# Local attention scores as 64x64 quadrant matmuls over pairs of token tiles

## The diff under test

The score products of two tiles are made together in the second tile's `wS`: sixteen products of 64x64 weights with 64 columns, each on 64 of the rows (one head of a pair) and 64 of the output partitions (one window). The even heads go to the bank of the first tile, the odd heads to that of the second; consecutive products use opposite quadrants. The first tile's `wS` now only writes its mask. Queries are kept plain in `QT`, one copy for a tile, so `QBD` and its clearing at the start go away. `wAV` now covers two tiles, with sixteen products into one bank and one copy and one subtraction of 512 columns; `wT` has four buffers where it had two. All waits follow from that, and `ORDER` and `BANKS` are new for every engine (left out below).

```diff
--- before.py
+++ after.py
@@ -33,7 +33,9 @@
 S = DEPTH * B
 U = 2 * S
 TU = NW // 2
+PU = TU // 2
 NT = U * TU
+NV = NT // 2
 JOBS = [(0, b, 0) for b in range(B)] + [(1, b, h) for b in range(B) for h in range(NQ)]
 NJ = len(JOBS)
 RB = 7
...
@@ -65,7 +67,7 @@
     "p": ("wVP", [(u, v) for u in range(U) for v in range(2)]),
     "s": ("wS", [(g,) for g in range(NT)]), "e": ("wE", [(g,) for g in range(NT)]),
     "i": ("wI", [(g,) for g in range(NT)]), "r": ("wTR", [(g,) for g in range(NT)]),
-    "v": ("wAV", [(g,) for g in range(NT)]), "w": ("wWO", [(u,) for u in range(U)]),
+    "v": ("wAV", [(g,) for g in range(NV)]), "w": ("wWO", [(u,) for u in range(U)]),
     "h": ("wHX", [(k,) for k in range(S)]), "l": ("wLT", [(k,) for k in range(S)]),
     "m": ("wLS", [(k,) for k in range(S)]), "k": ("wLN", [(k,) for k in range(S)]),
     "b": ("wLB", [(k,) for k in range(S)]), "f": ("wW2", [(k,) for k in range(S)]),
...
@@ -336,10 +338,10 @@
         rot_b = sb("rot_b", [P, 2, 4 * P])
         sq = sb("sq", [P, 4 * P])
         sumsq, norm_inv, newton = sb("sumsq", [P, 2, 32]), sb("norm_inv", [P, 2, 32]), sb("newton", [P, 2, 32])
-        QBD = sb("QBD", [P, NQB, 2, 2, 2, WIN])
+        QT = sb("QT", [P, NQB, 2, P])
         KT = sb("KT", [P, 2, 2, N])
         V = sb("V", [P, 2, NW - 1, 2 * P])
-        wT = sb("wT", [P, 2, 4 * P])
+        wT = sb("wT", [P, 4, 4 * P])
         OTH, OTL = sb("OTH", [P, 2, N], F32R), sb("OTL", [P, 2, N], F32R)
         wnegmax, wrowsum, winv = sb("wnegmax", [P, 8, 4]), sb("wrowsum", [P, 8, 4]), sb("winv", [P, 8, 4])
         stats, mv = sb("stats", [P, NI, 6]), sb("mv", [P, NI, 2])
@@ -511,7 +513,6 @@
                     k = 1 + 2 * half
                     nc.gpsimd.memset(f32(WH[:, half, k, 0:P]), 0.0).then_inc(consts_set, 1)
                     nc.gpsimd.memset(f32(WL[:, half, k, 0:P]), 0.0).then_inc(consts_set, 1)
-                nc.gpsimd.memset(QBD[:], 0.0).then_inc(consts_set, 1)
                 for item in POOLS:
                     kind = item[0]
                     if kind == "aTB":
@@ -610,7 +611,7 @@
                     if kind in ("wE", "aE"):
                         job = (kind[0] + "S", item[1])
                     if job in ring.act:
-                        act.wait_ge(bank_filled, ring.filled(job))
+                        act.wait_ge(bank_filled, ring.filled(("wS", job[1] | 1) if job[0] == "wS" else job))
                         ps = bank[:, ring.bank(job), :]
                     if kind == "aW":
                         n = item[1]
@@ -735,32 +736,29 @@
                         _, u, i = item
                         n = NI * u + i
                         if n >= NQB:
-                            act.wait_ge(bank_filled, ring.filled(("wS", n - NQB)))
+                            act.wait_ge(bank_filled, ring.filled(("wS", (n - NQB) // 2 * 2 + 1)))
                         if u >= 2:
-                            act.wait_ge(bank_filled, ring.filled(("wS", TU * (u - 2) + min(i + 1, TU - 1))))
+                            act.wait_ge(bank_filled, ring.filled(("wS", TU * (u - 2) + min(i + 1, TU - 1) // 2 * 2 + 1)))
                         if u == 1:
                             act.wait_ge(tables_ready, 4 * DEPTH)
-                        act.wait_ge(consts_set, 7)
-                        src = ps[:, 0:2 * P].rearrange("p (c w q) -> p c w q", c=2, w=2)
-                        nc.scalar.copy(QBD[0:64, n % NQB, :, :, 0, :], src[0:64])
-                        nc.scalar.copy(QBD[64:128, n % NQB, :, :, 1, :], src[64:128])
+                        nc.scalar.copy(QT[:, n % NQB, :, :], ps[:, 0:2 * P].rearrange("p (c t) -> p c t", c=2))
                         nc.scalar.copy(KT[:, u % 2, :, i * P:(i + 1) * P],
                                        ps[:, 2 * P:4 * P].rearrange("p (c t) -> p c t", c=2)).then_inc(act_used, 1)
                     elif kind == "wTR":
                         T = item[1]
-                        if T >= 2:
-                            act.wait_ge(bank_filled, ring.filled(("wAV", T - 2)))
-                        else:
+                        if T >= 4:
+                            act.wait_ge(bank_filled, ring.filled(("wAV", T // 2 - 2)))
+                        elif T < 2:
                             act.wait_ge(consts_ready, 2)
                             act.wait_ge(qkw_split, 2)
-                        nc.scalar.copy(wT[:, T % 2, :], ps).then_inc(act_used, 1)
+                        nc.scalar.copy(wT[:, T % 4, :], ps).then_inc(act_used, 1)
                     elif kind == "wAV":
                         g = item[1]
-                        u, t = g // TU, g % TU
+                        u, t = g // PU, g % PU
                         if u >= 1:
                             act.wait_ge(bank_filled, ring.filled(("wWO", u - 1)))
-                        nc.scalar.copy(OTH[:, :, t * P:(t + 1) * P],
-                                       ps[:, 0:2 * P].rearrange("p (c t) -> p c t", c=2)).then_inc(act_used, 1)
+                        nc.scalar.copy(OTH[:, :, t * 2 * P:(t + 1) * 2 * P],
+                                       ps.rearrange("p (c t) -> p c t", c=2)).then_inc(act_used, 1)
                     elif kind == "wLB":
                         s = item[1]
                         l = s // B
...
@@ -973,7 +971,7 @@
                         last.then_inc(dve_used, 1)
                     elif kind == "wS":
                         T = item[1]
-                        dve.wait_ge(bank_filled, ring.filled(item))
+                        dve.wait_ge(bank_filled, ring.filled(("wS", T | 1)))
                         if T >= 8:
                             dve.wait_ge(act_used, ring.act[("wS", T - 8)])
                         nc.vector.tensor_reduce(wnegmax[:, T % 8, :],
@@ -987,11 +985,12 @@
                         nc.vector.reciprocal(winv[:, T % 8, :], wrowsum[:, T % 8, :]).then_inc(winv_ready, 1)
                     elif kind == "wAV":
                         g = item[1]
-                        t = g % TU
+                        t = g % PU
                         dve.wait_ge(act_used, ring.act[item])
-                        nc.vector.tensor_tensor(OTL[:, :, t * P:(t + 1) * P],
-                                                ps[:, 0:2 * P].rearrange("p (c t) -> p c t", c=2),
-                                                f32(OTH[:, :, t * P:(t + 1) * P]), ALU.subtract).then_inc(dve_used, 1)
+                        nc.vector.tensor_tensor(OTL[:, :, t * 2 * P:(t + 1) * 2 * P],
+                                                ps.rearrange("p (c t) -> p c t", c=2),
+                                                f32(OTH[:, :, t * 2 * P:(t + 1) * 2 * P]), ALU.subtract)\
+                            .then_inc(dve_used, 1)
                     elif kind == "wWO":
                         u = item[1]
                         b = u // 2 % B
@@ -1205,21 +1204,28 @@
                         last.then_inc(bank_filled, 1)
                     elif kind == "wS":
                         T = item[1]
-                        u, t = T // TU, T % TU
-                        pe.wait_ge(act_used, ring.act[("wQT", u, t)])
+                        u, t = T // TU, T % TU // 2
                         pe.wait_ge(consts_ready, 2)
-                        for w in range(2):
-                            m = 1 if (t == 0 and w == 0) else 2
-                            mask = masks[:, m:m + 1, :].to_broadcast([P, 2, P])
-                            nc.tensor.matmul(ps[:, w * 2 * P:(w + 1) * 2 * P], ident_bf[:], mask,
-                                             start=w == 0, stop=False)
-                        for w in range(2):
-                            k0 = max(2 * t + w - 1, 0) * WIN
-                            for p in range(2):
-                                c = (2 * w + p) * P
-                                last = nc.tensor.matmul(ps[:, c:c + P],
-                                                        QBD[:, T % NQB, p, w, :, :].rearrange("p h q -> p (h q)"),
-                                                        KT[:, u % 2, p, k0:k0 + P], start=False, stop=w == 1 and p == 1)
+                        mask_of = lambda m, n: masks[:, m:m + 1, :].to_broadcast([P, n, P])
+                        if t == 0:
+                            nc.tensor.matmul(ps[:, 0:2 * P], ident_bf[:], mask_of(1, 2), start=True, stop=False)
+                            last = nc.tensor.matmul(ps[:, 2 * P:4 * P], ident_bf[:], mask_of(2, 2), start=False, stop=False)
+                        else:
+                            last = nc.tensor.matmul(ps[:], ident_bf[:], mask_of(2, 4), start=True, stop=False)
+                        if T % 2:
+
+                            pe.wait_ge(act_used, ring.act[("wQT", u, 2 * t + 1)])
+                            for a in range(2):
+                                i = 2 * t + a
+                                for p in range(2):
+                                    c = (2 * a + p) * P
```

(88 more changed lines are left out.)

## The computation

```python
# x: (4, 512, 128); all float32
xn = layernorm(x)
x = x + causal_attention(xn, Wq, Wk, Wv) + local_transformer(xn, ...)     # first block
xn = layernorm(x)
x = x + multi_query_attention(xn, ...) + swiglu_ffn(xn, ...)              # second block, 8 heads

# in local_transformer: 2 layers, 8 heads of 64, window 64, on h = token-shifted x
q, k, v = heads(h @ wqkv)                     # (b, 8, 512, 64)
q, k = rotary_xpos(l2norm(q) * qs, l2norm(k) * ks)
# each window of 64 queries sees its own 64 keys and the 64 before them
sim = einsum('bhwid,bhwjd->bhwij', bq * 8.0, look_around(bk))             # (b, 8, 8, 64, 128)
sim = where((i < j) | (i > j + 64) | (j == -1), -max, sim)
out = einsum('bhwij,bhwjd->bhwid', softmax(sim), look_around(bv))
x = x + merge(out) @ wo
x = x + geglu_ffn(layernorm(token_shift(x)))
```

## The kernel as it stood

| | before |
|---|---|
| median of 3 runs | 749.66 us |
| profiled execution, its own time | 750.74 us |
| its span in the trace | 748.7 us |
| busy: TensorE / its weight loads | 703.5 / 602.9 us |
| busy: VectorE / ScalarE / GpSimd | 601.8 / 568.5 / 506.6 us |
| chain that ended last: TensorE / GpSimd / VectorE / ScalarE | 65% / 18% / 8% / 5% |
| mean granted TensorE clock, share of full | 0.984 |

### Profiler output for the unedited kernel

One profiled execution on the slowest core, in us unless ns is written; L12 is line 12 of the kernel. 1 busy time (PEld: TensorE's weight loads), 2 busy tenths in 40 slices (PEclk: granted clock), 3 DMA queues, 4 the chain that ended last, 5 costly groups with the idle time before them and its releaser, 6 DMA issues.

```text
span 748.7 us, 15685 instructions
## 1 busy us (share of the span) xinstructions
PE 703.5 (94%) x5368; PEld 602.9 (81%) x5368; DVE 601.8 (80%) x1362; ACT 568.5 (76%) x1599; POOL 506.6 (68%) x621
## 2 busy tenths in 40 slices
PE   5578999998999999999999999999999999999997
PEld 4466787877788787877788988888888988898886
DVE  6969788687787887998887778788877879888775
ACT  5568888998889898797977967766667756776664
POOL 5978878888889889899868455444554445444452
PEclk9679999999999999999999999999999999999999
DMA  7300001001000000210000000000000000000000
GB/s 219 96 23 1 23 2 28 18 2 43 8 26 23 23 22 23 68 40 23 22 2 22 1 1 2 0 1 16 0 2 1 16 0 2 1 2 15 1 0 15
DMA packets 14990, 15.60 MB, mean 21 GB/s; under 512 B 1728, under 2 KB 12736, under 8 KB 14912
## 3 DMA queue, kind: packets, MB, share of 16 engines
q1 hardware_dynamic: 14912, 14.61, 6.9%
HBM read 7.26 MB, written 1.05 MB: 11 GB/s over the span
## 4 chain that ended last, share of the span: by engine, by line
PE 65%; POOL 18%; DVE 8%; ACT 5%; issue 3%; DMA 1%; SPq 1%; POOLq 0%; DVEq 0%; ACTq 0%
PE bank L216 14%; PE bank L217 13%; PE bank L218 13%; PE bank L1113 7%; PE bank L1220 4%; POOL rot L545 3%; PE bank L1204 3%; POOL rot L571 3%; PE bank L1245 3%; POOL weights L577 2%; PE bank L1228 2%; PE y_ps L216 1%; POOL w_l L529 1%; PE y_ps L218 1%; PE y_ps L217 1%
## 5 line engine op out<-in xcount | busy, mean ns | idle before, releaser
L583 POOL TENSOR_TENSOR weights<-weights,inv 128x512 f32<-128x512 f32 (+3 forms) x144 | 145.1, 1013 | 129.4 <-DVE inv L901 129.2
L676 ACT ACTIVATE weights<-bank,negmax 128x512 f32<-128x512 f32 (+3 forms) x144 | 97.5, 677 | 36.8 <-DVE negmax L894 20.0
L908 DVE TENSOR_TENSOR WL<-bank,WH 128x512 fp32r<-128x512 f32 (+3 forms) x144 | 94.9, 662 | 16.5 <-ACT WH L699 8.7
L699 ACT CAST WH<-bank 128x512 fp32r<-128x512 f32 (+3 forms) x144 | 82.2, 572 | 30.6 <-PE bank L1113 29.2
L894 DVE TENSOR_REDUCE negmax<-bank 128x1 f32<-128x512 f32 (+3 forms) x144 | 95.0, 660 | 12.4 <-PE bank L218 9.5
L545 POOL TENSOR_TENSOR rot<-rot,rot_b 128x512 f32<-128x512 f32 x64 | 83.6, 1307 | 23.7 <-DVE rot_b L972 23.7
L683 ACT ACTIVATE weights<-bank,wnegmax 128x128 f32<-128x128 f32 x256 | 91.6, 383 | 5.7 <-PE bank L1228 3.0
L1113 PE MATMUL bank<-ident,weights 128*128 128x128 f32 x552 | 84.0, 273 | 0.3 <-ACT weights L676 0.3
L216 PE MATMUL bank<-WH,VH 128*128 128x256 f32 x280 | 80.2, 286 | 0.9 <-DVE WL L908 0.8
L217 PE MATMUL bank<-WL,VH 128*128 128x256 f32 x280 | 79.0, 282 | 0.0
L218 PE MATMUL bank<-WH,VL 128*128 128x256 f32 x280 | 79.0, 282 | 0.0
(11 more groups left out here) (183 smaller groups left out, 2109.5 us busy)
## 6 DMA issues: line engine op xcount, KB each, us to landing
V<-V SPq DMA_DIRECT2D x32, 192.0 KB, 2.9
V<-l_w_all_in SPq DMA_DIRECT2D x6, 259.5 KB, 3.2
gl<-l_w_all_in SPq DMA_DIRECT2D x6, 259.5 KB, 3.1
x_tok<-l_x_in SPq DMA_DIRECT2D x4, 256.0 KB, 6.2
out_dram<-x_tok SPq DMA_DIRECT2D x4, 256.0 KB, 2.3
KT<-l_rotary_in SPq DMA_DIRECT2D x1, 512.0 KB, 4.3
tables<-l_w_all_in SPq DMA_DIRECT2D x1, 512.0 KB, 3.6
tables<-l_w_all_in SPq DMA_DIRECT2D x1, 448.0 KB, 3.5
```

Source lines behind the costliest of these rows:

```text
L583: nc.gpsimd.tensor_tensor(w, w, inv[:, T % 8:T % 8 + 1].to_broadcast([P, n]), ALU.mult)\
L676: nc.scalar.activation(weights[:, k, 0:n], ps[:, 0:n], ACT.Exp, bias=negmax[:, T % 8:T % 8 + 1], accum_out=rowsum[:, T % 8:T % 8 + 1]).the ...
L908: nc.vector.tensor_tensor(WL[:, half % 2, 0:n, q:q + P], ps[:, 0:n * P].rearrange("p (k q) -> p k q", q=P), f32(WH[:, half % 2, 0:n, q:q + ...
```

## A guess before measuring

The prediction took TensorE to bound the kernel and summed 749.7 us less 9 us for TensorE, less 1 us for ScalarE and VectorE copies and subtractions, plus 2 us for the pairing, to 742 us, range 732 to 751 us.

## Measured

New time over old: 0.9831, so faster.

The median after the change is 737.13 us (736.45 to 737.59, 4 runs) beside 749.75 us before on the same chip: a ratio of 0.9831, 95% interval 0.9814 to 0.9848, or 12.6 us less. The span of the profiled execution fell from 748.7 to 734.4 us, which is 14.3 us: the execution that was profiled before the change took 750.74 us, more than the median.

A forecast was written before the change was run, and what follows sets the result against it.

The forecast's parts named there:

- TensorE bounds the kernel where the change acts: Around the local stage: TensorE, busy 95.42 of 100 us from 250 us, sets the time; savings before 435 us pull the end forward.
- The saving on TensorE, put at 8 to 10 us: Score products of tile pairs: quadrant products starting 0.035 to 0.04 us apart save 8 to 10 us over 32 pairs.
- A us of TensorE is a us of the kernel: Before 435 us: TensorE time taken out shortens the kernel, less waits on GpSimd; 9 us entered the sum in full.
- ScalarE off the bound, worth 1 us: Query and value copies: ScalarE loses 23 and 5 us, off the bound, so only 1 us counts, as shorter waits.
- The pairing costs 2 us: Local softmax: the first tile waits until both are scored and GpSimd is fed in bursts, costing 2 us.
- The rival: quadrants as slow as the 64-row transposes: Score products: starts 0.075 us apart make sixteen cost 0.3 us more than the old eight; 759 us, chance of slower 0.15.

## Looking back

### Why the direction and the range held, and two terms of the sum did not

**The main cause.** The change made the kernel 12.6 us faster (749.75 to 737.13 us) because it takes work off two engines that hold the local stage together. On TensorE, score products of 64x64 quadrants overlap, so that the scores are busy 35.3 us where they were 67.6 us. On ScalarE, one query copy for a tile is saved, 25.0 us of its busy time when it is put back. With the products reordered so that they alternate between two quadrants, the kernel took 746.64 us; with the copy made in two halves again, 745.72 us; with both, 753.05 us. These two savings are thus worth 15.9 us on the new lists. What is left of the change with both put back, the pairing and the new lists above all, costs 3.4 us against before.

**TensorE bounds the kernel where the change acts: half right.** TensorE was busy 95.42 of 100 us in the window from 250 us, so the prediction let its time decide there. After the change it is busy 89.89 us in that window and GpSimd 91.92 us. Cutting 27.2 us out of GpSimd's scaling in the changed kernel brought 7.1 us more, and 25.0 us put back on ScalarE cost 8.6 us. No engine bounds this stage alone. After 350 us TensorE does, at 98.4 us of 100 and more in each full window, before and after.

**The saving on TensorE, put at 8 to 10 us: mis-sized.** The prediction took a group of eight records for eight score products of two tiles. A float32 score product leaves two records in this trace, so it was four products of one tile, and two tiles cost twice what was thought. It also gave the new products 64 columns where they have 128. The trace shows 32 records in 1.10 us for a pair, 0.027 us apart, where the old ones were 0.112 us apart: four times as fast at the same number of columns. TensorE's busy time fell by 23.2 us, over twice the term of 9 us. The Trainium skill, page "TensorE: Matmul & The Clock Gate", section "Part 3: Packing small matmuls — row/col tiling", says that matmuls at different tile positions of the array run concurrently. This trace agrees: four records of score products start within 0.02 us, and the next four 0.11 us later, about the time from one 128x128 record to the next before.

**A us of TensorE is a us of the kernel: failed.** The prediction said that waits on GpSimd would be taken off, but its sum pulled the end forward by all that it gave to TensorE. Of the 23.2 us, 8.9 us came back as idle time of TensorE (45.2 to 54.1 us). Where the overlap of quadrants was reduced, 17.1 us more on TensorE cost 9.5 us. So a saving put at less than half its size and a worth put at nearly twice its size offset each other: 9 us stood in the sum, and 9.5 us were measured for 17.1 of the 23.2 us. That is luck.

**ScalarE off the bound, worth 1 us: failed.** The sizes of its work were about right: 23 us for the query copy and 5 us for the paired value copy were forecast, and ScalarE was busy 30.4 us less. The worth was not. ScalarE was busy 83.40 us in the window from 250 us, and this was read as slack. With the copy in two halves the kernel lost 8.6 us. On the kernel before, with half of its score products left out, dropping a copy brought 3.0 us. The copies stand between the transposes and the scores, so they lengthen the path through the stage as well as fill the engine. The runs show the worth, not which of the two it comes from. The Trainium skill, page "TensorEngine Tiling (Array Packing)", section "PSUM Bottleneck", says "Tiling speeds up TensorE but not PSUM evacuation", and that after a fourfold speedup the copy out of PSUM may become the bottleneck. The 8.6 us fit that in part: the copy counts, but no engine is the bottleneck alone here.

**The pairing costs 2 us: right in sign.** With two quadrants in turn in place of four and the copy in two halves, the changed kernel took 753.05 us, 3.4 us over before, although TensorE was still busy 5.7 us less (697.8 against 703.5 us) and VectorE 3.0 us less. Whether that is the wait for the second tile or the new order of steps wasn't separated. In all, the sum gave the two savings 10 us and the pairing 2 us, and they measured 15.9 and 3.4 us; that is most of why 742 us came out 4.9 us above the measured time.

**The rival: quadrants as slow as the 64-row transposes.** It had them start 0.075 us apart, for 759 us. Their records start 0.027 us apart on average.

**What stays open.** On the kernel before, leaving out half of the score products and one query copy took 24.0 us off TensorE and 28.7 us off ScalarE and brought 8.0 us. On the changed kernel 17.5 and 26.3 us on these engines were worth 15.9 us. The savings aren't equal in kind, and the lists differ throughout, so no single wait was shown to make the difference. Nor was the clock separated: between 56 and 63 us it was granted at 0.55 after the change and at 1.00 before, and what that cost isn't shown. The paired value step wasn't measured alone.

### What to carry to other kernels

Where a stage keeps three engines at 78 to 95%, read none of them as slack: here 17 us on TensorE, 25 us on ScalarE and 27 us on GpSimd were worth 9.5, 8.6 and 7.1 us. Before a duration from a timeline goes into a sum, divide the count of its group by the number of steps in the program; a factor of two in the records is found that way. Zero blocks in a block-diagonal operand can be turned into concurrent quadrants. The order of the products matters: 32 records took 1.10 us where consecutive products went through all four quadrants, and 1.59 us where they alternated between two.

### What the runs showed of the hardware

Four 64x64 quadrants with 128 float32 columns each ran side by side: records started in fours within 0.02 us and mostly 0.11 us from four to four, 0.027 us from record to record on average, against 0.112 us for a record of a full 128x128 product of as many columns. The order of issue decides this: the same 32 records, with only two quadrants in turn, were 1.59 us long, (1.59 - 0.27) / 31 = 0.043 us apart on average. Half the overlap would be twice 0.027, or 0.054 us. The first and the last part of that group keep this pace, with twos 0.11 us apart; why the middle was faster isn't settled.
